# A graph network kernel: Pool's loops around its indirect DMAs written out, indices read in place

## The diff under test

Every engine loop of Pool is replaced by a loop of the building program, so that all DMAs stand one after another in Pool's instructions. The staging tiles and copies are gone: each DMA reads its index column from the full index tile. The records shrink from four words to two (source, weight) and land in one tile, of which the source index and the weight are strided views; the records of the second order become one word, read from the destination array; the inverse roots are scattered from and gathered into their full tiles. The semaphores that guarded staging and landing tiles go too. The other stages' loops change as those shown.

```diff
-        self.src_idx = [sb(f"src_idx{o}", [P, T], I32) for o in (0, 1)]
-        self.dst_idx = [sb(f"dst_idx{o}", [P, T], I32) for o in (0, 1)]
+        self.records = sb("records", [P, T, 2], I32)
+        self.other = sb("other", [P, T, 1], I32)
+        self.own = [sb(f"own{o}", [P, T], I32) for o in (0, 1)]
+        self.src_idx = [self.records[:, :, SRC:SRC + 1], self.own[BY_SRC][:, :].unsqueeze(2)]
+        self.dst_idx = [self.own[BY_DST][:, :].unsqueeze(2), self.other[:, :, :]]
         self.tail_idx = [sb(f"tail_idx{o}", [P, T], I32) for o in (0, 1)]
-        self.weight = sb("weight", [P, T, 1])
+        self.weight = self.records[:, :, WEIGHT:WEIGHT + 1].bitcast(F32)
...
-def fetch_records(nc, m, pool, o, records, fetch):
-
-    stage, got, s_stage, s_taken, s_in = fetch
-    other, column = (m.src_idx[o], SRC) if o == BY_DST else (m.dst_idx[o], DST)
-    copies = 2 if o == BY_DST else 1
-
-    def take(i, slot):
-        hold(pool, m.passed, s_in[slot], i * (16 * G) + 16 * G)
-        nc.gpsimd.tensor_copy(other[:, group(i, slot)], got[slot][:, :, column]).then_inc(s_taken, 1)
-        if o == BY_DST:
-            nc.gpsimd.tensor_copy(m.weight[:, group(i, slot), 0].bitcast(I32), got[slot][:, :, WEIGHT]).then_inc(s_taken, 1)
-
-    def body(i, first):
-        for slot in (0, 1):
-            g = i * 2 + slot
-            if not first:
-                hold(pool, m.passed, s_taken, (g - 1) * copies)
-            stage_columns(pool, nc, m, stage, m.edge_no[o], i, slot, s_stage, g + 1)
-            gather(pool, got[slot], records, stage[slot], s_in[slot])
-            if not (first and slot == 0):
-                take(i - (1 - slot), 1 - slot)
-    turns(pool, body)
-    take(PAIRS - 1, 1)
-    pool.wait_ge(s_taken, NG * copies)
+def fetch_records(pool, table, idx, records, sem):
+
+    for t in range(T):
+        pool.indirect_dma_start(records[:, t, :], None, table, bass.IndirectOffsetOnAxis(ap=idx[:, t:t + 1], axis=0)).then_inc(sem, 16)
+    pool.wait_ge(sem, 16 * T)
...
-def stage_columns(pool, nc, m, stage, idx, i, slot, s_stage, count):
-
-    nc.gpsimd.tensor_copy(stage[slot][:, :], idx[:, group(i, slot)]).then_inc(s_stage, 1)
-    hold(pool, m.passed, s_stage, count)
-
-
-def stage_group(pool, nc, m, stage, idx, g, s_stage):
-
-    nc.gpsimd.tensor_copy(stage[:, :], idx[:, group_of(g)]).then_inc(s_stage, 1)
-    hold(pool, m.passed, s_stage, g + 1)
-
-
-def gather(pool, out, table, stage, sem):
+def gather(pool, out, table, idx, g, sem):
     for k in range(G):
+        t = g * G + k
         pool.indirect_dma_start(out[:, k, :], None, table,
-                                bass.IndirectOffsetOnAxis(ap=stage[:, k:k + 1], axis=0)).then_inc(sem, 16)
-
-
-def scatter(pool, table, rows, stage, sem):
+                                bass.IndirectOffsetOnAxis(ap=idx[:, t, :], axis=0)).then_inc(sem, 16)
+
+
+def scatter(pool, table, rows, idx, g, sem):
 
     for k in range(G):
-        pool.indirect_dma_start(table, bass.IndirectOffsetOnAxis(ap=stage[:, k:k + 1], axis=0), rows[:, k, :], None,
+        t = g * G + k
+        pool.indirect_dma_start(table, bass.IndirectOffsetOnAxis(ap=idx[:, t, :], axis=0), rows[:, k, :], None,
                                 bounds_check=N - 1, oob_is_err=False).then_inc(sem, 16)
...
-            def body(i, first):
-                for slot in slots:
-                    g = i * DEEP + slot
-                    if not first:
-                        hold(pool, m.passed, s_h, g - 3)
-                        hold(pool, m.passed, s_stored[slot], i * 16)
-                    stage_group(pool, nc, m, stage[slot], m.src_idx[o], g, s_stage)
-                    gather(pool, got[slot], x, stage[slot], s_got[slot])
-            turns(pool, body, count=FOURS)
+            for g in range(NG):
+                i, slot = divmod(g, DEEP)
+                if i:
+                    pool.wait_ge(s_h, g - 3)
+                    pool.wait_ge(s_stored[slot], i * 16)
+                gather(pool, got[slot], x, m.src_idx[o], g, s_got[slot])
...
-def put_dinv(nc, m, pool, i, slot, first, slots):
-
-    stage, value, s_stage, s_value, s_moved = slots
-    g = i * 2 + slot
-    if not first:
-        hold(pool, m.passed, s_moved[slot], i * (16 * G))
-    nc.gpsimd.tensor_copy(value[slot][:, :], m.dinv_src[:, group(i, slot), 0]).then_inc(s_value, 1)
-    hold(pool, m.passed, s_value, g + 1)
-    stage_columns(pool, nc, m, stage, m.tail_idx[BY_SRC], i, slot, s_stage, g + 1)
+def put_dinv(pool, m, g, sem):
+
     for k in range(G):
-        pool.indirect_dma_start(m.dinv_table, bass.IndirectOffsetOnAxis(ap=stage[slot][:, k:k + 1], axis=0),
-                                value[slot][:, k:k + 1], None, bounds_check=N - 1, oob_is_err=False).then_inc(s_moved[slot], 16)
-
-
-def get_dinv(nc, m, pool, slots):
-
-    stage, value, s_stage, s_copied, s_moved = slots
-
-    def body(i, first):
-        for slot in (0, 1):
-            g = i * 2 + slot
-            if not first:
-                hold(pool, m.passed, s_copied, g - 1)
-            stage_columns(pool, nc, m, stage, m.dst_idx[BY_SRC], i, slot, s_stage, g + 1)
-            for k in range(G):
-                pool.indirect_dma_start(value[slot][:, k:k + 1], None, m.dinv_table,
-                                        bass.IndirectOffsetOnAxis(ap=stage[slot][:, k:k + 1], axis=0)).then_inc(s_moved[slot], 16)
-            if not (first and slot == 0):
-                take(i - (1 - slot), 1 - slot)
-
-    def take(i, slot):
-        hold(pool, m.passed, s_moved[slot], i * (16 * G) + 16 * G)
-        nc.gpsimd.tensor_copy(m.dinv_dst[:, group(i, slot), 0], value[slot][:, :]).then_inc(s_copied, 1)
-    turns(pool, body)
-    take(PAIRS - 1, 1)
-    pool.wait_ge(s_copied, NG)
+        t = g * G + k
+        pool.indirect_dma_start(m.dinv_table, bass.IndirectOffsetOnAxis(ap=m.tail_idx[BY_SRC][:, t:t + 1], axis=0),
+                                m.dinv_src[:, t, :], None, bounds_check=N - 1, oob_is_err=False).then_inc(sem, 16)
+
+
+def get_dinv(pool, m, sem):
+
+    for t in range(T):
+        pool.indirect_dma_start(m.dinv_dst[:, t, :], None, m.dinv_table,
+                                bass.IndirectOffsetOnAxis(ap=m.dst_idx[BY_SRC][:, t, :], axis=0)).then_inc(sem, 16)
+    pool.wait_ge(sem, 16 * T)
...
-            def body(i, first):
-                for slot in (0, 1):
-                    g = i * 2 + slot
-                    if not first:
-                        hold(pool, m.passed, s_scat[slot], i * (16 * G))
-                    stage_columns(pool, nc, m, numbers, m.tail_idx[o], i, slot, s_numbers, g + 1)
-                    hold(pool, m.passed, s_d, g + 1)
-                    scatter(pool, m.h0_table, d[slot], numbers[slot], s_scat[slot])
-            turns(pool, body)
+            for g in range(NG):
+                pool.wait_ge(s_d, g + 1)
+                scatter(pool, m.h0_table, d[g % 2], m.tail_idx[o][:, :].unsqueeze(2), g, s_scat[g % 2])
...
-            def body(i, first):
-                for slot in (0, 1):
-                    if not first:
-                        hold(pool, m.passed, s_stored[slot], i * 16)
-                    stage_columns(pool, nc, m, numbers, m.dst_idx[BY_DST], i, slot, s_numbers, i * 2 + slot + 1)
-                    gather(pool, xd[slot], x, numbers[slot], s_xd[slot])
-            turns(pool, body)
-            fetch_records(nc, m, pool, BY_SRC, records, fetch)
+            for g in range(NG):
+                i, slot = divmod(g, 2)
+                if i:
+                    pool.wait_ge(s_stored[slot], i * 16)
+                gather(pool, xd[slot], x, m.dst_idx[BY_DST], g, s_xd[slot])
+            fetch_records(pool, dst.rearrange("(e a) -> e a", a=1), m.edge_no[BY_SRC], m.other, s_records)
...
-    records = np.zeros((E, 4), np.int32)
-    records[:, SRC], records[:, DST], records[:, WEIGHT] = array("src"), array("dst"), array("edge_weight").view(np.int32)
+    records = np.zeros((E, 2), np.int32)
+    records[:, SRC], records[:, WEIGHT] = array("src"), array("edge_weight").view(np.int32)
```

More of the change, by code:

```diff
@@ L41 @@
 BY_DST, BY_SRC = 0, 1
-SRC, DST, WEIGHT = 0, 1, 2
+SRC, WEIGHT = 0, 1
 TABLE_ROWS = 11
@@ L440, in index_edges @@
     s_count, s_counted, s_root = m.sem("counts"), m.sem("counts_carried"), m.sem("count_roots")
-    fetch = record_slots(m, ctx, "rec0_")
+    s_records = m.lasting_sem("records0_in")
     @block.sync
@@ L459, in _ @@
         pool.wait_ge(s_ids, 1)
-        fetch_records(nc, m, pool, BY_DST, records, fetch)
+        fetch_records(pool, records, m.edge_no[BY_DST], m.records, s_records)
     @block.vector
@@ L478, in _ @@
             steps.link(v.scalar_tensor_tensor(node_f[:, :], code[:, 1:T + 1], float(HALF - CODE), row_f[:, :], ALU.add, ALU.add))
-            own = m.dst_idx[o] if o == BY_DST else m.src_idx[o]
-            steps.inc(v.tensor_scalar(own[:, :], node_f[:, :], float(N - 1), None, ALU.min))
```

(137 more changed lines are left out.)

## The computation

```python
h = relu(layernorm(x)); x = x + batchnorm(relu(segment_sum(h[src], dst) @ W.T + b))
h = relu(layernorm(x)); x = x + relu(segment_sum(softmax_by_dst(att) * (v[src] @ rel_msg), dst))
        # att = ((q[dst] + edge_weight * rel_att) * k[src]).sum(-1) / sqrt(16), 8 heads
h = relu(layernorm(x)); x = x + relu(segment_sum((h @ kernel)[dst] * dinv[src] * dinv[dst], src) + bias)
        # dinv = 1 / sqrt(number of edges that leave the node)
h = relu(layernorm(x)); x = x + segment_sum(softmax_by_src(leaky_relu(s[src] + s[dst])) * kan(h)[dst], src)
```

## Baseline

| | us |
|---|---|
| Median of 3 runs (lowest to highest) | 4780.37 (4776.22 to 4780.75) |
| Profiled execution: span | 4779.9 |
| Profiled execution: Pool busy | 3036.2 (64% of the span), 3303 instructions |
| VectorE busy | 2758.2 (58%) |
| TensorE busy | 1131.2 (24%) |
| ScalarE busy | 1073.9 (22%) |
| DMA engines, Pool's software queue q0 | 87,808 packets, 9.9% of the 16 engines' span |
| Instruction queues q14 and q8 | 37 and 11 packets, 0.30 and 0.18 MB |

### Profiler output for the unedited kernel

One profiled execution on the slowest core, in us unless ns is written; L12 is line 12 of the kernel. 1 busy time (PEld: TensorE's weight loads), 2 busy tenths in 40 slices (PEclk: granted clock), 3 DMA queues, 4 the chain that ended last, 5 costly groups with the idle time before them and its releaser, 6 DMA issues. The chain is left out here.

```text
span 4779.9 us, 40329 instructions
## 1 busy us (share of the span) xinstructions
PE 1131.2 (24%) x7088; PEld 998.6 (21%) x7088; DVE 2758.2 (58%) x7590; ACT 1073.9 (22%) x1882; POOL 3036.2 (64%) x3303
## 2 busy tenths in 40 slices
PE   0000005650000015554300000002222249993000
PEld 0000004540000014444300000002122148983000
DVE  7400775434469136666681564887666658887643
ACT  0000333210000014444220000332111148884100
POOL 0476775767777767777577676776777765540376
PEclk9999999875555556666655555555555569996555
DMA  9200332327777112222050222331111122110122
GB/s 387 62 1 12 99 93 109 115 89 264 248 259 266 33 57 91 84 85 89 27 201 28 69 80 66 95 92 60 64 65 65 60 68 56 54 50 0 49 85 69
DMA packets 168224, 459.72 MB, mean 96 GB/s; under 512 B 66346, under 2 KB 69756, under 8 KB 168176
## 3 DMA queue, kind: packets, MB, share of 16 engines
q1 hardware_dynamic: 67932, 271.30, 15.9%
q0 software_dynamic: 87808, 123.63, 9.9%
q10 hardware_dynamic: 12436, 64.31, 3.4%
HBM read 195.06 MB, written 269.97 MB: 97 GB/s over the span
## 5 line engine op out<-in xcount | busy, mean ns | idle before, releaser
L644 POOL DMA_INDIRECT h_table<-t_d,t_numbers x392 | 424.5, 1083 | 174.7 <-issue 133.4
L644 POOL DMA_INDIRECT out_x<-f_row,f_numbers x392 | 405.0, 1033 | 171.2 <-issue 106.0
L637 POOL DMA_INDIRECT rec_slot<-in_records,rec_numbers x392 | 411.4, 1049 | 150.4 <-issue 107.1
L2047 PE MATMUL kan_val<-w_kan,kan_cube 128*128 128x128 f32 x2352 | 281.2, 283 | 0.0
L2047 PEld LDWEIGHTS kan_val<-w_kan,kan_cube 128*128 128x128 f32 x2352 | 280.4, 201 | 0.0
L637 POOL DMA_INDIRECT kan_hd<-h_table,kan_numbers x196 | 231.1, 1179 | 74.7 <-issue 52.8
L790 POOL DMA_INDIRECT dinv_table<-dinv_value,dinv_numbers x196 | 226.4, 1155 | 76.4 <-issue 51.2
L637 POOL DMA_INDIRECT dense_xd<-in_x,dense_numbers x196 | 208.1, 1062 | 76.0 <-issue 52.4
L1296 ACT ACTIVATE at_h<-at_hg,at_shift,at_rstd 128x128 f32<-128x128 f32 x196 | 78.4, 480 | 786.9 <-DVE at_shift L670 786.9
L1330 PE MATMUL at_turned<-ident,at_h 128*128 128x128 f32 x392 | 97.5, 426 | 644.8 <-ACT at_h L1296 594.6
L805 POOL DMA_INDIRECT dinv_value<-dinv_table,dinv_numbers x196 | 202.7, 1034 | 74.1 <-issue 53.1
(11 more groups left out here) (343 smaller groups left out, 5260.4 us busy)
## 6 DMA issues: line engine op xcount, KB each, us to landing
h_table<-table_zeros SPq DMA_DIRECT2D x71, 704.0 KB
dense_in<-in_x SPq DMA_DIRECT2D x55, 896.0 KB, 6.8
out_x<-dense_out ACTq DMA_DIRECT2D x55, 896.0 KB, 7.1
h_table<-w_zeros SPq DMA_DIRECT2D x32, 832.0 KB, 3.5
h_table<-t_zeros SPq DMA_DIRECT2D x28, 832.0 KB
x_src<-l_got SPq DMA_DIRECT2D x28, 448.0 KB, 3.0
x_dst<-dense_xd ACTq DMA_DIRECT2D x28, 448.0 KB, 3.0
at_xs<-x_src SPq DMA_DIRECT2D x28, 448.0 KB, 3.6
```

Of the source, the lines that this page charges most:

```text
L637: pool.indirect_dma_start(out[:, k, :], None, table, bass.IndirectOffsetOnAxis(ap=stage[:, k:k + 1], axis=0)).then_inc(sem, 16)
L644: pool.indirect_dma_start(table, bass.IndirectOffsetOnAxis(ap=stage[:, k:k + 1], axis=0), rows[:, k, :], None, bounds_check=N - 1, oob_is_ ...
L2047: ins = nc.tensor.matmul(val[slot][:, k, :], part[:, k * D:(k + 1) * D], m.w_kan[:, n, :], start=False, stop=False)
```

## Expected

Pool was taken to bound almost every stage touched; 320 us of borders plus some 70 us of further copies, less neighbour-row loss, left about 375 us, against 5 to 30 us of code fetch: 4410 us, range 4355 to 4500 us.

## On the chip

The edit saved 5.8% of the run time.

The changed kernel takes 4505.46 us (median of 4 runs, 4504.17 to 4507.28) against 4780.56 us (median of 4, 4776.22 to 4786.43) of the kernel before beside it: ratio 0.9424, 95% interval 0.9411 to 0.9438, so 275 us less. The profiled execution spans 4505.4 us.

What follows compares the result with a forecast made beforehand.

Steps and rivals of the forecast that it cites:

- The size of what is removed: Group borders outside KAN: 0.88 us per group, 13 x 28 groups, 320 us; with further copies and neighbour-row loss about 375 us.
- 70 us for further copies: Record and dinv streams lose more copies of 0.2 to 0.4 us with waits; dense-stage copies average 0.90 us; an estimate.
- Its cause: At a group's border the DMA waits 0.97 us for the 0.21 us staging copy; without staging the plain 0.30 us remains.
- The 0.98 us of each DMA should stay: Indirect DMAs on Pool keep 0.98 us each and the 0.30 us gap, since table rows and index counts are unchanged.
- KAN gives nothing: In the KAN stage no gain, because Pool already waits 107.5 us for VectorE there.
- The neighbour-row stage gives less than its 18 us: VectorE waits only 52.1 us for gathers there, 36.2 us of it once, so most of 18 us may not come through.
- Fetching the longer program costs 5 to 30 us: Pool's 2,744 indirect DMAs written out must be fetched as straight-line code, some 5 to 30 us in all.
- The slow side: Code fetch stalls Pool at every DMA or so, 0.20 us each, 549 us, ending near 4950 us; chance of slower 0.04.

## Afterwards

### Why the prediction was right and wrong

The forecast was 4410 us with a range of 4355 to 4500 us; the kernel took 4505.5 us. The direction was right, and the gain was 275 us instead of about 370 us.

**Main cause of the gain.** Pool bounds nearly all stages, and what stood between its indirect DMAs at a group's border went away: outside the KAN stage Pool's time between its indirect DMAs fell by 368 us, of which 91 us came back as longer DMAs. Three separate things made that border. With Pool's loops alone written out, which also drops an unneeded semaphore increment behind each register wait, the kernel took 4649.7 us (ratio 0.9741); with the loops written out and the increments kept it took 4776.0 us (0.9994). So the increments were worth some 121 us and the loops nothing measurable. The staging copies and the waits for them were worth some 131 us: put back alone into the changed kernel they gave 4631.4 us (0.9698), and the copies without their waits 4566.2 us (0.9561), half and half. The landing tiles of records and roots, with the wider records, were the remaining 21 us. All three are net prices, since each also moved when the DMAs meet VectorE's work.

**The size of what is removed: right, partly by luck.** The prediction took 0.88 us per group in 13 streams, 320 us, plus 70 us for further copies, less 15 us that the neighbour rows might not give: about 375 us. The time between DMAs outside the KAN stage fell by 368 us. But 0.88 us is the border of a scatter. A gather's was 0.72 us (a copy of 0.21 us and a gap of 0.81 us in place of the plain 0.30 us), and 8 of the 13 streams are gathers, so the plain borders came to about 270 us. The rest, for the most part further and slower copies with their waits, came to nearly 100 us, more than the 70 us.

**Its cause: half wrong.** The prediction said that the DMA waits 0.97 us for the copy, and so gave the whole border to staging. In a gather stage that wait is 0.27 us by itself; 0.54 us more came from the increment after the wait. Before a scatter the wait is 0.80 us and the increments add 0.17 us. The trace of the kernel before held a sign of it: the groups ahead of the engine loop have a gap of 0.27 us, those in it 0.81 us.

**"The 0.98 us of each DMA should stay": the step that failed.** It is nearly the whole miss of 95 us. Outside the KAN stage the indirect DMAs took 91 us more after the change (2738 against 2647 us), and 368 - 91 = 277 us is the gain there. The page before already showed that 0.98 us holds in calm stretches alone: its groups of indirect DMAs had means up to 1.18 us. The DMAs got longer because more of them start while VectorE runs a wide operation. In the two finish stages VectorE's operation is released by the landing of the last scatter, so Pool and VectorE keep a fixed phase; the copy and its gap had by chance kept most of the next DMAs clear of it. Without them the second DMA of a group starts about 0.2 us into the operation and takes 1.7 us. Two proofs: small copies that delay VectorE by about half a microsecond there made the changed kernel faster, 4477.5 us, with both finish stages 16 us shorter each; and with VectorE's operations there cut to one column the scatters took 0.98 us and the kernel 4453.9 us. That is shown for the two finish stages, 34 us of the 91 us. For the two streams of the dense stage (27 us), the transform (13 us) and the first scatter (11 us) it is read from the trace alone: of the 201 DMAs over 1.05 us there, 192 overlap a wide VectorE operation with two inputs. In the dense stage part of the cost is also older than the change. VectorE had held up staging copies before: of the 27 between the DMAs that fetch destination rows, 13 overlapped a wide operation with two inputs and took 1.3 to 2.0 us instead of 0.2 us, all 27 together 25.0 us. With the copies gone the DMAs of that stream took 13.9 us more.

**KAN gives nothing: right.** The stage went from 418.6 to 415.5 us, and Pool's waiting for VectorE in it rose from 107.5 to 152.6 us.

**The neighbour-row stage gives less than its 18 us: wrong.** It went from 275.6 to 257.4 us, the full 18 us. VectorE's waits there shrank from 52.1 to 37.7 us. Beside the first one of each kernel (36.2 and 35.1 us) that is 15.9 us of slack before and 2.6 us after, so it was just enough.

**Fetching the longer program costs 5 to 30 us: not seen between DMAs.** (The point forecast had counted 5 us of it, the low end.) Gaps above 1.2 us between DMAs of a group, less the plain 0.3 us each, sum to 28 us before (16 gaps) and 19 us after (7 gaps, the longest 7.2 us), though instruction packets rose from 37 to 60. What lies outside the stages grew by 6 us, for which no cause was traced. The slow side, a stall at every DMA, didn't happen: the plain gap stayed 0.30 us, and with the loops alone written out and the increments kept the time was the same (0.9994).

### What to carry to other kernels

When one engine issues back to back and another is released by its landings, the two hold a fixed phase; shortening the first moves the phase, and operations that just missed each other may meet. Sum what is removed, then ask what each remaining instruction will newly overlap, and compare mean durations of the same instruction by stage: a mean above the calm value before the change says that such meetings are there already. Before a gap is put down to a copy or to a loop, look for the same pair elsewhere in the trace, ahead of the loop for example. Here that pair had the 0.54 us in it before any experiment; only a run could tell that it was the increment and not the loop.

### What the runs showed of the hardware

- A bare semaphore increment on Pool's queue behind a wait, with nobody waiting for it, cost 0.54 us between a copy and the next indirect gather (0.81 against 0.27 us). Before a scatter, where two waits each had one, it was 0.17 us (0.97 against 0.80 us). All of them together cost 2.5% of the kernel.
- A wait for a copy just made on Pool left 0.27 us before an indirect gather but 0.80 us before an indirect scatter with a bounds check; without the wait it was 0.16 us before either. Why the scatter pays more wasn't tried.
- Of the indirect DMAs in the changed kernel, 339 started at least 0.12 us into a wide (128x896 or wider) VectorE operation with two inputs in SBUF, and at least 0.12 us before its end. All 339 ended 0.81 to 0.91 us after that operation, and 329 of them took over 1.05 us. Where one of the two inputs lay in PSUM, none of 28 was lengthened. (Counted from the timelines of both engines, with the KAN stage.)
- One wide input can do the same: all 46 that started in this way inside a TENSOR_SCALAR of 128x896 ended 0.80 to 0.83 us after it, 19 of them over 1.05 us. Of 26 inside a wide reduction none was lengthened, nor were 4 inside a wide reciprocal.
- The Trainium skill, in "SBUF — State Buffer", section "Who interferes with whom", says that a VectorE instruction with two SBUF inputs contends with a GpSimd instruction that reads SBUF, and that `tensor_reduce` doesn't contend; the counts above agree with both. The same section infers that `tensor_tensor` leaves the making of DMA descriptors alone. For indirect DMAs, whose indices lie in SBUF, the 1.74 us scatter and the run with narrow operations show otherwise, and the measurement decides.
